# Attention of a four-layer kernel: query halves, exponentials over three banks, transposes in the idle value bank

**Profile.** The page is one execution under the profiler, slowest core; times in us unless marked ns, Lnnn a source line. Parts: engine busy times, 40 slices in busy tenths (PEclk is TensorE's granted clock), DMA queues, the critical chain, the costliest instruction groups (busy, mean ns, idle before and its releaser), DMA issues.

```text
span 943.1 us, 16089 instructions
## 1 busy us (share of the span) xinstructions
PE 798.2 (85%) x5291; PEld 405.4 (43%) x5291; DVE 543.6 (58%) x1108; ACT 604.5 (64%) x933; POOL 76.4 (8%) x75
## 2 busy tenths in 40 slices
PE   3431877999999972399999999999999999999996
PEld 1221555777677752123333333333344444444442
DVE  2997796666676766413223222234366767776675
ACT  5312433788888831088988889889755555565553
POOL 2515211000000014200000000000000000000000
PEclk9755896999999977699999999999999999999998
DMA  7000000000000020001101101100000000000000
GB/s 234 0 0 25 1 1 1 2 2 0 0 0 0 1 73 0 1 1 34 35 1 33 33 0 33 33 0 1 1 1 1 1 0 12 1 11 1 1 11 12
DMA packets 18084, 14.17 MB, mean 15 GB/s; under 512 B 1093, under 2 KB 14840, under 8 KB 18040
## 3 DMA queue, kind: packets, MB, share of 16 engines
q1 hardware_dynamic: 18040, 13.60, 4.8%
HBM read 12.55 MB, written 1.05 MB: 14 GB/s over the span
## 4 chain that ended last, share of the span: by engine, by line
PE 38%; issue 11%; ACT 7%; DVE 5%; POOL 1%; DVEq 0%; POOLq 0%; ACTq 0%
PE pb L1809 12%; PE pb L1491 9%; PE pb L1506 7%; ACT ex_scores L1413 6%; PE pb L1795 6%; PE pb L1479 2%; DVE x L1436 1%; PE pb L1385 1%; DVE fd_hl L1742 1%; DVE x L1078 1%; POOL pj_sc L1050 1%; DVE pj_stats L1068 0%; ACT ex_scores L1711 0%; DVE moe L1734 0%; DVE fd_stats L1629 0%
## 5 line engine op out<-in xcount | busy, mean ns | idle before, releaser
L1413 ACT ACTIVATE ex_scores<-pb 128x1024 f32<-128x1024 f32 x256 | 242.3, 1030 | 62.7 <-PE pb L1506 61.8
L1711 ACT ACTIVATE ex_scores<-pb 128x512 f32<-128x512 f32 x128 | 76.4, 597 | 108.4 <-PE pb L1809 108.4
L1491 PE MATMUL pb<-ex_scores,va 128*32 128x512 f32 x1024 | 136.2, 604 | 11.4 <-ACT ex_scores L1413 7.2
L1749 DVE SCALAR_TENSOR_TENSOR ex_scores<-pb,ex_scores 128x512 f32<-128x512 f32 x128 | 88.4, 691 | 73.7 <-PE pb L1809 60.7
L879 DVE TENSOR_TENSOR hl<-h,hh 128x512 f16<-128x512 f32 x128 | 88.0, 691 | 50.5 <-ACT hh L859 49.4
L1506 PE MATMUL pb<-qT,kT 32*128 32x512 f32 x512 | 112.7, 443 | 3.8 <-ACT ex_scores L1413 1.9
L858 ACT ACTIVATE h<-pb,b_now 128x512 f32<-128x512 f32 x128 | 91.4, 714 | 30.4 <-DVE b_now L876 13.4
L1506 PEld LDWEIGHTS pb<-qT,kT 32*128 32x128 f32 x512 | 51.5, 183 | 107.0 <-ACT ex_scores L1413 71.6
L1809 PE MATMUL pb<-xh,w1h 128*128 128x512 f16 x256 | 97.0, 379 | 0.0
L1809 PE MATMUL pb<-xl,w1h 128*128 128x512 f16 x256 | 97.0, 379 | 0.0
L1809 PE MATMUL pb<-xh,w1l 128*128 128x512 f16 x256 | 97.0, 379 | 0.0
(11 more groups left out here) (265 smaller groups left out, 1118.9 us busy)
## 6 DMA issues: line engine op xcount, KB each, us to landing
raw<-in_L_ffn_w_dram SPq DMA_DIRECT2D x16, 256.0 KB, 5.9
at_raw<-in_L_ffn_Wg_dram SPq DMA_DIRECT2D x8, 256.0 KB, 2.7
at_raw<-in_L_ffn_Wu_dram SPq DMA_DIRECT2D x8, 256.0 KB, 3.0
at_raw<-in_L_ffn_Wd_dram SPq DMA_DIRECT2D x8, 256.0 KB, 3.8
x<-in_L_attn_x_dram SPq DMA_DIRECT2D x4, 256.0 KB, 3.0
out_dram<-moe SPq DMA_DIRECT2D x4, 256.0 KB, 2.3
w_k<-in_L_attn_W_key_dram SPq DMA_DIRECT2D x1, 256.0 KB, 2.8
w_v<-in_L_attn_W_value_dram SPq DMA_DIRECT2D x1, 256.0 KB, 3.1
```

The costliest lines, as they stand in the source:

```text
L1413: nc.scalar.activation(ex[:, kt % 2, n % HPG, :], ring(pos), ACT.Exp).then_inc(exp_done, 1)
L1491: last = nc.tensor.matmul(pv_ps[h * AUG:(h + 1) * AUG, cols], va[:, par, kt, h, :], ex[:, kt % 2, h, cols], start=(kt == 0), stop=(kt == G ...
L1749: nc.vector.scalar_tensor_tensor(out=h32[:, k % 2, :], in0=up_ps(k), scalar=1.0 / W_SCALE, in1=silu[:, k % 2, :], op0=ALU.mult, op1=ALU.mu ...
```

**Starting point.**

| what | us |
|---|---|
| time, median of three | 946.46 |
| span of the profiled execution | 943.1 |
| ScalarE busy over the span | 604.5 |
| TensorE busy over the span | 798.2 |
| first exponential starts | 403.3 |
| last exponential starts | 671.9 |
| expert layer, first activation | 675.9 |

**Computes.**

```python
        def _ialsh_mask(qkh, hash_a):
            norms = jnp.linalg.norm(qkh, axis=-1, keepdims=True)
            max_norm = jnp.max(norms, axis=2, keepdims=True)
            xk = qkh * (U_IALSH / jnp.maximum(max_norm, 1e-12))
            nk2 = jnp.sum(xk * xk, axis=-1, keepdims=True)
            P = jnp.concatenate([xk, 0.5 - nk2, 0.5 - nk2 * nk2], axis=-1)
            q_unit = qkh / jnp.maximum(norms, 1e-12)
            zeros = jnp.zeros_like(nk2)
            Q = jnp.concatenate([q_unit, zeros, zeros], axis=-1)
            hq = Q @ hash_a >= 0.0
            hk = P @ hash_a >= 0.0
            same = hq[..., :, None] == hk[..., None, :]
            return jnp.where(same, 0.0, NEG).astype(qkh.dtype)
...
        b, l, d = hidden_states.shape
        qk = hidden_states @ qk_w.T + qk_b
        v = hidden_states @ v_w.T + v_b

        def split(x):
            return x.reshape(b, l, HEADS, DH).transpose(0, 2, 1, 3)
        qkh, vh = (split(qk), split(v))
        scores = jnp.einsum('bhqd,bhkd->bhqk', qkh, qkh) / math.sqrt(DH)
        scores = scores + _ialsh_mask(qkh, hash_a)
        probs = jax.nn.softmax(scores, axis=-1)
        ctx = jnp.einsum('bhqk,bhkd->bhqd', probs, vh)
        return ctx.transpose(0, 2, 1, 3).reshape(b, l, d)

    def _L1_ffn_ref(hidden_states, Wg, Wu, Wd):
```

**Change tried.** A unit of work is now one group, one half of the queries (512) and one key tile: four blocks of scores, one per head, each of one PSUM bank. Blocks go round six banks, and ScalarE takes the exponentials of three blocks (128x1536) in one instruction, which alternates between two places of three banks; a wide exponential can span two units. The results go to a buffer of 15 blocks, and the values of a unit follow two units behind its scores. Bank 6 accumulates the values of the first half and bank 7 those of the second. The transposes, of four tiles each, go into the value bank that is idle at that time, and VectorE copies 128x512 at a time. The loops over groups are written out, and the preparation of the next group's sides, the output and the weight split are ordered by halves.

```diff
+    LAG = 2
+    HALVES = T // CH
+    UPG = HALVES * GT
+    UNITS = NG * UPG
+    WIDE = 3
+    BLOCKS = UNITS * HPG
+    EXPS = -(-BLOCKS // WIDE)
+    EXB = 5 * WIDE
...
-    rden = sb("at_rden", [P, GT, HPG])
+    rden = sb("at_rden", [P, TPC, HPG])
-    ring = lambda pos: pb[:, 2 * (pos % 3):2 * (pos % 3) + 2, :].rearrange("p a n -> p (a n)")
-    pv_ps = pb[:, 6:8, :].rearrange("p a n -> p (a n)")
+    s_bank = lambda blk: pb[:, blk % (2 * WIDE), :]
+    ex_of = lambda blk: ex[:, blk % EXB, :]
+    pv_bank = lambda half: pb[:, 6 + half, :]
...
-    uses = [("S", n) for n in range(GT * HPG)]
-    uses.insert(8, ("O", 0))
-    uses.insert(25, ("Q", 0))
-    uses.insert(26, ("K", 0))
-    assert len(uses) == 35
-    POS = {kind: pos for pos, (kind, n) in enumerate(uses) if kind != "S"}
-    LEN = 36
...
+    XAT = ((NG - 1) * UPG + 6) * HPG // WIDE
+
+    def of_unit(u):
+
+        return u // UPG, (u % UPG) // GT, u % GT
...
-        def group(G, par, first, last):
-            for pos, (kind, n) in enumerate(uses):
-                if kind == "S":
-                    kt = n // HPG
-                    act.wait_ge(s_ready, G * (GT * HPG) + (n + 1))
-                    if n % HPG == 0 and not (first and kt < 2):
-                        act.wait_ge(pv_done, G * GT + (kt - 1))
-                    nc.scalar.activation(ex[:, kt % 2, n % HPG, :], ring(pos), ACT.Exp).then_inc(exp_done, 1)
-                if kind == "Q" and last:
-                    following.take_x(act, 0, ring(pos)[:, 0:CH])
-
-        groups(act, group)
+        for n in range(EXPS):
+            lo, hi = n * WIDE, min((n + 1) * WIDE, BLOCKS)
+            act.wait_ge(s_ready, hi)
+            if lo >= EXB:
+                act.wait_ge(pv_done, (hi - 1 - EXB) // HPG + 1)
+            b0, e0 = lo % (2 * WIDE), lo % EXB
+            nc.scalar.activation(ex[:, e0:e0 + hi - lo, :], pb[:, b0:b0 + hi - lo, :], ACT.Exp).then_inc(exp_done, 1)
+            if n == XAT:
+                following.take_x(act, 0, pv_bank(1))
...
+        def take_q(G, half, ps):
+            dve.wait_ge(q_turned, HALVES * G + half + 1)
+            nc.vector.tensor_copy(qT[:, G % 2, half * CH:(half + 1) * CH], ps).then_inc(qT_ready, 1)
+
+        def take_k(G, half, ps):
+            dve.wait_ge(k_turned, HALVES * G + half + 1)
+            nc.vector.tensor_copy(kT[:, G % 2, half * CH:(half + 1) * CH], ps).then_inc(kT_ready, 1)
+
+        def take_pv(G, half):
+            dve.wait_ge(pv_done, G * UPG + (half + 1) * GT)
+            nc.vector.tensor_copy(oT[:, half * CH:(half + 1) * CH], pv_bank(half)).then_inc(oT_ready, 1)
...
+        prepare(0)
+        take_q(0, 0, pb[:, 0, :])
+        take_k(0, 0, pb[:, 1, :])
+        take_q(0, 1, pb[:, 2, :])
+        take_k(0, 1, pb[:, 3, :])
+        for G in range(NG):
+            if G >= 1:
+                take_pv(G - 1, 1)
+                take_out(dve, G - 1, 1, pv_bank(1))
+            if G < NG - 1:
+                prepare(G + 1)
+                take_q(G + 1, 0, pv_bank(1))
+                take_q(G + 1, 1, pv_bank(1))
+            else:
                 following.norm_in_stats(dve, 0)
                 following.norm_in(dve, 0)
+            split(G)
+            take_pv(G, 0)
+            take_out(dve, G, 0, pv_bank(0))
+            if G < NG - 1:
+                take_k(G + 1, 0, pv_bank(0))
+                take_k(G + 1, 1, pv_bank(0))
+            else:
                 following.norm_in_stats(dve, 1)
                 following.low_x(dve, 0)
-
-        prepare(0, 0, True)
-        take_sides(0, 0)
-        groups(dve, group)
-        take_pv(NG - 1)
+        take_pv(NG - 1, 1)
...
+    def turn_out(pe, G, half):
+        pe.wait_ge(oT_ready, HALVES * G + half + 1)
+        for i in range(TPC):
+            t = half * TPC + i
+            last = nc.tensor.transpose(pv_bank(half)[:, i * P:(i + 1) * P], oT[:, t * P:(t + 1) * P], g.ident[:, :])
+        last.then_inc(o_turned, 1)
...
+        def scores(u):
+            G, half, kt = of_unit(u)
+            if kt == 0:
+                pe.wait_ge(qT_ready, HALVES * G + half + 1)
+            if half == 0 and kt % TPC == 0:
+                pe.wait_ge(kT_ready, HALVES * G + kt // TPC + 1)
+            if u == 0:
+                pe.wait_ge(qT_ready, 2)
+                pe.wait_ge(kT_ready, 2)
             for h in range(HPG):
...
+                blk = u * HPG + h
+                if blk >= 2 * WIDE and blk % WIDE == 0:
+                    pe.wait_ge(exp_done, blk // WIDE - 1)
+                part = slice(h * AUG, (h + 1) * AUG)
+                nc.tensor.matmul(s_bank(blk), kT[part, G % 2, kt * P:(kt + 1) * P],
+                                 qT[part, G % 2, half * CH:(half + 1) * CH], start=True, stop=True).then_inc(s_ready, 1)
+
+        def values(u):
+            G, half, kt = of_unit(u)
+            pe.wait_ge(exp_done, min(-(-(u + 1) * HPG // WIDE), EXPS))
+            if kt == 0 and half == 0 and G >= 1:
+
+                pe.wait_ge(kT_ready, HALVES * (G + 1))
+            if kt == 0 and half == 1 and G < NG - 1:
+                pe.wait_ge(qT_ready, HALVES * (G + 2))
+            if kt == 0 and half == 1 and G == NG - 1:
+                pe.wait_ge(following.xh_ready, 1)
+            for h in range(HPG):
+                last = nc.tensor.matmul(pv_bank(half)[h * AUG:(h + 1) * AUG, :], va[:, G % 2, kt, h, :], ex_of(u * HPG + h),
                                         start=(kt == 0), stop=(kt == GT - 1))
...
+            last.then_inc(pv_done, 1)
+
+        def aside(u):
+            G, half, kt = of_unit(u)
+            if half == 0 and kt == 3 and G >= 1:
+                turn_out(pe, G - 1, 1)
+            if half == 0 and kt == 5:
+                if G >= 1:
+                    pe.wait_ge(o_ready, HALVES * G)
+                if G < NG - 1:
+                    pe.wait_ge(prep_ready, G + 2)
+                    turn(qs, 0, pv_bank(1), q_turned)
+                else:
+                    following.turn_x(pe, 0, pv_bank(1))
+            if half == 0 and kt == 7 and G < NG - 1:
+                pe.wait_ge(qT_ready, HALVES * (G + 1) + 1)
+                turn(qs, 1, pv_bank(1), q_turned)
+            if half == 1 and kt == 3:
+                turn_out(pe, G, 0)
+            if half == 1 and kt == 5 and G < NG - 1:
+                pe.wait_ge(o_ready, HALVES * G + 1)
+                turn(ks, 0, pv_bank(0), k_turned)
+            if half == 1 and kt == 7 and G < NG - 1:
+                pe.wait_ge(kT_ready, HALVES * (G + 1) + 1)
+                turn(ks, 1, pv_bank(0), k_turned)
 
         warm(5)
         pe.wait_ge(prep_ready, 1)
...
+        turn(qs, 0, pb[:, 0, :], q_turned)
+        turn(ks, 0, pb[:, 1, :], k_turned)
+        turn(qs, 1, pb[:, 2, :], q_turned)
+        turn(ks, 1, pb[:, 3, :], k_turned)
         warm(1)
...
+        for u in range(UNITS):
+            scores(u)
+            if u >= LAG:
+                values(u - LAG)
+            aside(u)
+        for u in range(UNITS - LAG, UNITS):
+            values(u)
...
-        m.ex = sb("ex_scores", [P, 2, HPG, T])
+        m.ex = sb("ex_scores", [P, 15, CH])
```

More of the change, by code:

```diff
@@ L1417, in scalar, with take_out @@
-        groups(act, group)
+        for n in range(EXPS):
[7 more added lines that the diff above has]
+                following.take_x(act, 0, pv_bank(1))
+    def take_out(dve, G, half, turned_ps):
+        out = turned_ps.rearrange("p (t h r) -> p t h r", t=TPC, h=HPG)
+        dve.wait_ge(o_turned, HALVES * G + half + 1)
+        nc.vector.reciprocal(rden[:, :, :].rearrange("p t (h o) -> p t h o", o=1), out[:, :, :, DH:DH + 1]).then_inc(rden_ready, 1)
+        dve.wait_ge(rden_ready, HALVES * G + half + 1)
+        rows = lambda buf: buf.rearrange("p t h d -> p (t h) d")
+        nc.vector.tensor_tensor(
+            rows(g.ctx[:, G, half * TPC:(half + 1) * TPC, :, :]),
+            rows(out[:, :, :, 0:DH]),
+            rden[:, :, :].rearrange("p t (h o) -> p (t h) o", o=1).broadcast_to([P, TPC * HPG, DH]), ALU.mult).then_inc(o_ready, 1)
@@ L1419, in vector, with prepare @@
     def vector(dve):
[L1420 to L1424, removed]
+        def prepare(G):
+            if G >= 1:
+                dve.wait_ge(k_turned, HALVES * G)
+            nc.vector.tensor_copy(va[:, G % 2, :, :, 0:DH].rearrange("p t h d -> p (t h) d"), one_group(g.v, G))
             write_sides(nc, dve, g, G, qs, ks, scaled, prep_step, prep_ready, True)
[L1427 to L1456, removed]
+        def take_q(G, half, ps):
+            dve.wait_ge(q_turned, HALVES * G + half + 1)
+            nc.vector.tensor_copy(qT[:, G % 2, half * CH:(half + 1) * CH], ps).then_inc(qT_ready, 1)
@@ new lines, in take_k, with split @@
+        def take_k(G, half, ps):
[4 more added lines that the diff above has]
+            nc.vector.tensor_copy(oT[:, half * CH:(half + 1) * CH], pv_bank(half)).then_inc(oT_ready, 1)
+        def split(e):
+            dve.wait_ge(raw1_in[e % 2], (e // 2 + 1) * 48)
```

(56 more changed lines are left out.)

**Forecast.** ScalarE and TensorE were taken as nearly level in the attention. Exponentials of 29.2 us plus 2.8 us of bubbles, transposes and preparation gave 32.0 us a group, 14 us less in all: 932 us, range 922 to 946.

**Effect.** New time over old: 1.0265, so slower.

The changed kernel takes 972.36 us (median of four, 968.55 to 974.24) against 946.55 us for the kernel before: a ratio of 1.0265, 95% interval 1.024 to 1.029. It is slower by about 26 us. The exponentials now run from 405.0 us to 703.0 us, 298.0 us in place of 269.6 us, so the attention holds the whole loss; it also begins 1.7 us later. The profile is of the slowest of the four executions, and their times go with the mean granted clock: 968.55 us at 0.923, 970.74 us at 0.918, 973.97 and 974.24 us at 0.915.

The account below looks back on a forecast made before the run.

Parts of the forecast that it names:

- The exponentials' own time: ScalarE in attention: exponentials of three banks every 1.37 us, so a group's 64 blocks fill 29.2 us, 1 us less.
- The waits around transposes and output copies: ScalarE's waits for scores in attention, about 3.5 us a group: most can go as transposes leave the ring.
- Four scores at once: TensorE: four scores of a unit, for four heads in four row parts, at least as quick as 0.73 us.
- the guess of 1 us for them and the preparation: Attention groups: the six short transposes and VectorE's preparation add, as a guess, 1 us a group.
- The bubble: ScalarE: one exponential in four has a value set between its scores, a wait of some 0.3 us, near 1.8 us a group.
- The strongest way to the other side: Rival: value sets and transposes stall ScalarE twice in four; group 35 us, kernel 957 us; chance of slower 0.18.

**Why the prediction was wrong.**

The cause, outright: with only two places of score banks, TensorE puts a value set (the value matmuls of a unit) of 1.0 us, and at times a set of transposes, between the release of a place and the exponential that reads it, and the single exponential that runs meanwhile (1.33 us from its start to the next at the quickest) is too short to cover it: from the release to the start 1.98 us pass, of which it covers 1.29 us. With the three scores of each exponential issued together, and all else as changed, the kernel takes 923.2 us instead of 972.36 us; with exponentials of two banks in three places it takes 915.35 us, and with the same exponentials in only two places 961.81 us. The attention's loss of 28 us is by estimate half this wait (14 us at full clock) and half a lower TensorE clock (about 14 us with the stage's start and end). With the scores issued together ScalarE's waits for scores from 437 to 639 us fall from 41.2 to 7.1 us, and the clock is 1.00 from 437 us on.

- **The exponentials' own time** was forecast to fall from 30.2 to 29.2 us a group. The direction was right and the size too large: where nothing holds them, two-bank exponentials start 0.90 us apart (28.9 us a group) and those of three 1.33 us apart (28.4 us). The gain is some 0.5 us a group, since the rate of 0.94 us read from the kernel before still held some waiting.
- **The waits around transposes and output copies** were forecast to go, since they leave the score ring. That holds, but not in this kernel: with exponentials of two banks in three places ScalarE is busy 29.88 us of 30. With two places the transposes came back as waits; issuing each of them twice cost 2.3 us a group more (one execution, 993.68 us), which suggests that the guess of 1 us for them and the preparation was too small by more than half.
- **Four scores at once** were expected to be at least as quick as before, and are: 0.44 us from their start to the next value set, against 0.67 us for the same number before. But one score alone holds the engine for 0.42 us, so a unit that is cut by a wait pays nearly double, and this was not in the sum. The Trainium skill, "TensorEngine Tiling (Array Packing)", Key Properties, says that a change of tiling mode drains the engine. The trace does not show a price of this apart: 0.42 us pass from one score to the first value matmuls, in another mode, and 0.45 us from the first four value matmuls to the next four, in the same mode.
- **The bubble**, ScalarE's wait where a value set stands between the scores of one exponential, is the step that failed first. It was put at 0.3 us in every fourth exponential, from 1.6 to 1.7 us between the freed place and the start; the trace has 1.98 us and a bubble of 0.69 us, and 1.28 us where transposes follow the values. The missing 0.3 us is the lone score's 0.42 us and the last scores' 0.56 us until the exponential starts, which the sum had taken as one 0.73 us with overlap. The sum put bubbles, transposes and preparation at 2.8 us a group; at full clock they hold the group at 35.5 us, 7.1 us above the 28.4 us of the exponentials alone, where 32.0 us was forecast.
- **The strongest way to the other side**, value sets and transposes that stall ScalarE until a group takes 35 us, is what happened in size, at 35.5 us at full clock; it had been priced at 957 us. It counted two stalls in four exponentials, and the trace has 42 waits in 115 exponentials from 437 to 639 us, three in eight, dips included.
- **The clock** was in no term. The page before shows 1.00 through the attention, and the sum took this as given for a kernel in which TensorE waits more. By estimate the dips to 1.2 GHz carry the time from near 957 us to 972 us. With TensorE's waits filled by useless matmuls the granted clock is 1.00 from 420 to 670 us, and the kernel takes 967.42 us although a group then needs 36.15 us at full clock. That the dips go when the waits are filled is shown; what about the waits brings them is not.

**What to carry to other kernels.**

For each place of a ring that two engines share, add up what the producer does, in its order, from the release of the place to the last thing the reader needs, and compare it with the reader's work in the other places: for the same six banks, three places give the time of two exponentials of 0.90 us, 1.8 us of cover, and two places that of one, 1.33 us. Larger instructions save little (here some 0.5 us of 29 us) and take away a place; if they are wanted, the producer's order must follow the reader's blocks. When a change makes the matmul engine wait, read the granted clock after it before the lost time is put down to the waits alone.

**What was not expected of the hardware.**

- The granted clock fell to 0.50 without any long pause: between 570 and 575 us TensorE was busy 4.05 us of 5, with waits of 0.8 us at the most, and the next 5 us ran at 1.2 GHz. A kernel of the same pace at full clock, with two banks in two places, kept 1.00 from 437 to 641 us; its waits for exponentials in about the same stretch come to 16.6 us, none much above 0.4 us, against 25.0 us and up to 0.8 us.
- A score matmul of 32 rows alone takes as long before the next value set (0.42 us) as four of them in four row parts (0.44 us).
- An exponential costs 0.452 us a bank at two banks and 0.444 us at three when they follow each other without a wait (0.90 and 1.33 us from start to start), though single ones last 1.05 us and 1.45 us: in a row the fixed part hardly shows.
